# Spreading the zero reads of an edge gather over 3200 rows in a graph network kernel

### Which function is being tuned?

```python
def _L0_gnn_ref(x, edge_index, ...):
    def sage_conv(x, edge_index, W_l, b_l, W_r, num_segments):
        src, dst = (edge_index[0], edge_index[1])
        agg = jax.ops.segment_sum(x[src], dst, num_segments=num_segments)
        return agg @ W_l.T + b_l + x @ W_r.T
    ...
def _L1_gnn_ref(...):        # three convolutions, hidden size 128
    def _gcn_conv(x, src, dst, norm, W, b, n_nodes):
        h = x @ W
        msg = h[src] * norm[:, None]
        out = jax.ops.segment_sum(msg, dst, num_segments=n_nodes)
        return out + b
    ...
def _L2_gnn_ref(...):
    w_e = (eh @ en2_w.T + en2_b).reshape(-1, D, D)     # a 32x32 matrix for each edge
    for _ in range(STEPS):                             # 6 steps
        msg = jnp.einsum('ei,eio->eo', out[src], w_e)
        agg = jax.ops.segment_sum(msg, dst, num_segments=n_nodes) + conv_bias
        m = jax.nn.relu(agg)
        h = _gru_cell(m, h, gru_wih, gru_whh, gru_bih, gru_bhh)
        out = h
    return out
# _L3_gnn_ref: two relational layers of the same pattern
h = jnp.maximum(_layernorm(x, axis=-1), 0.0)
x = x + _L0_gnn_ref(h, edge_index, ...)
...
```

### What was edited?

`last_of` no longer starts as all zeros: the first value of each pair starts as the number of a zero row behind the sums, one number for 32 nodes (3200 rows for 102,400 nodes), made by a scan from 1.0 with a base for each group of 32 partitions. `table` and `table4` get 1024 rows of 128 (of 4 x 128) at their end, zeroed at the start from `scan`; their 4096 quarter rows hold the 3200. Degrees stay 0 and the gathers are the same instructions.

```diff
--- before.py
+++ after.py
@@ -267,8 +267,11 @@
     def dram(name, shape, dt=F32):
         return nc.dram_tensor(name, shape, dt, kind="Internal").ap()
 
-    table = dram("table", (1 + EC, P))
-    table4 = dram("table4", (2 + EC, T, P))
+    NO_RUN = (EC + 2) * T
+    SPARE = NODES // P
+    ZERO_ROWS = P * (-(-SPARE // P) + 1)
+    table = dram("table", (1 + EC + ZERO_ROWS, P))
+    table4 = dram("table4", (1 + EC + ZERO_ROWS, T, P))
     last_of = dram("last_of", (NODES, 2))
     x_sp = dram("x_sp", (2, P, EC))
     d_sp = dram("d_sp", (2, P, EC))
@@ -305,6 +308,7 @@
         s_root, s_newton = one("s_root"), one("s_newton")
         s_set, s_pset, s_aset = one("s_set_dve"), one("s_set_pe"), one("s_set_act")
         s_table, s_nodes, s_scat, s_end4 = one("s_table"), one("s_nodes"), one("s_scat"), one("s_end4")
+        s_spare, SPARE_STEPS = s_pairs, T + 4
         s_tg = [one("s_tg0"), one("s_tg1")]
         s_sc = [one("s_sc0"), one("s_sc1")]
 
@@ -400,6 +404,9 @@
         deg_wide = [[ring[2 + k][:, u * WB:u * WB + WB] for u in SPACES] for k in (0, 1)] + [[blocks4[:, 2 * k + u, :] for u in SPACES] for k in (0, 1)]
         conv_first, conv_joined = [w[1], w[2]], [w[3], w[4]]
         conv_second = [[ring[4 + k][:, u * WB:u * WB + WB] for u in SPACES] for k in (0, 1)]
+        spare_base = sb("spare_base", [P, 1])
+        spare_ones, spare_ramp = ring_all[:, 0:SPARE], ring_all[:, SPARE:2 * SPARE]
+        spare_pairs = ring_all[:, 2 * SPARE:4 * SPARE]
         carry4, carry_in, one_run = sb("carry4", [P, T]), sb("carry_in", [P, T]), sb("one_run", [P, T])
         run_len, run_none, quarter_of = sb("run_len", [P, 1]), sb("run_none", [P, 1]), sb("quarter_of", [P, 1])
         idx_first_run = sb("idx_first_run", [P, 1], I32)
@@ -547,10 +554,12 @@
                 sp.dma_start(idx[k][:], ins[name]).then_inc(s_idx, 16)
 
             sp.wait_ge(s_set, 1)
-            sp.dma_start(last_of.rearrange("(p n) two -> p (n two)", p=P), scan[:, 0:NODES * 2 // P]).then_inc(s_start, 16)
+            sp.wait_ge(s_spare, SPARE_STEPS)
+            sp.dma_start(last_of.rearrange("(p n) two -> p (n two)", p=P), spare_pairs).then_inc(s_start, 16)
+            sp.dma_start(table[EC + 1:EC + 1 + ZERO_ROWS, :].rearrange("(p n) f -> p (n f)", p=P), scan[:, 0:ZERO_ROWS]).then_inc(s_start, 16)
+            sp.dma_start(table4[EC + 1:EC + 1 + ZERO_ROWS].rearrange("(p n) t f -> p (n t f)", p=P), scan[:, 0:T * ZERO_ROWS]).then_inc(s_start, 16)
             sp.dma_start(table[0:1, :], scan[0:1, 0:P]).then_inc(s_start, 16)
             sp.dma_start(table4[0:1].rearrange("a t f -> a (t f)"), scan[0:1, 0:T * P]).then_inc(s_start, 16)
-            sp.dma_start(table4[EC + 1:EC + 2].rearrange("a t f -> a (t f)"), scan[0:1, 0:T * P]).then_inc(s_start, 16)
 
             def tables(name):
 
@@ -855,7 +864,7 @@
 
             q = p_["T_setup"]
             pool.wait_ge(s_set, 18)
-            pool.wait_ge(s_start, 64)
+            pool.wait_ge(s_start, 80)
 
             def body(i, par, j):
                 ready(pool, "tab_rm", par, q.n("tab_rm", par, j))
@@ -885,7 +894,7 @@
 
             def fetch_pairs(i, par, j):
 
-                pool.wait_ge(s_pairs, i + 1)
+                pool.wait_ge(s_pairs, SPARE_STEPS + i + 1)
                 settle(pool)
                 fetch(i, idx["src"], slot[par], last_of, lambda k: pair_slot[par][:, k, :], s_tg[par], slots[0], 1, 0)
             pool.sem_inc(s_pairs, 2)
@@ -1858,7 +1867,7 @@
                 stored(act, "st_d", par, p_["T_setup"].last("st_d", par) + 1)
             nodes("N_early", 0, EARLY)
             q = p_["ENDS"]
-            act.wait_ge(s_pairs, EB + 2)
+            act.wait_ge(s_pairs, SPARE_STEPS + EB + 2)
 
             def body(i, par, j, q=q):
                 spent(act, "ends_bc", par, q.n("ends_bc", par, j))
@@ -2366,11 +2375,20 @@
 
             v.memset(n_var[:], 1.0)
             v.memset(scan[:], 0.0).then_inc(s_set, 1)
+            v.memset(spare_ones, 1.0).then_inc(s_spare, 1)
+            v.memset(spare_pairs, 0.0).then_inc(s_spare, 1)
+            for t in range(T):
+                v.memset(spare_base[quarter_rows(t), :], float(NO_RUN + t * SPARE - 1)).then_inc(s_spare, 1)
+            dve.wait_ge(s_spare, T + 2)
+            v.tensor_tensor_scan(spare_ramp, spare_ones, spare_ones, spare_base[:], ALU.mult, ALU.add).then_inc(s_spare, 1)
+            dve.wait_ge(s_spare, T + 3)
+            v.tensor_copy(spare_pairs.rearrange("p (k two) -> p k two", two=2)[:, :, 0:1], spare_ramp.rearrange("p (k a) -> p k a", a=1)
+                          ).then_inc(s_spare, 1)
             dve.wait_ge(s_bd, 16 * 2 * T)
             v.tensor_tensor(keep[:], h[0][:].bitcast(I32), h[1][:].bitcast(I32), ALU.is_equal).then_inc(s_set, 1)
             dve.wait_ge(s_set, 2)
             v.tensor_tensor_scan(first[:], keep[:], keep[:], 1.0, ALU.min, ALU.min).then_inc(s_set, 1)
-            dve.wait_ge(s_start, 64)
+            dve.wait_ge(s_start, 80)
             dve.wait_ge(s_set, 3)
             v.tensor_tensor_scan(scan[:, 1:EC + 1], keep[:], keep[:], 0.0, ALU.mult, ALU.add).then_inc(s_set, 1)
             dve.wait_ge(s_const, 16 * 10)
@@ -2413,7 +2431,7 @@
             for c in range(LANES):
                 stored(dve, "st_out", c, EARLY)
             q = p_["ENDS"]
-            dve.wait_ge(s_pairs, EB + 2)
+            dve.wait_ge(s_pairs, SPARE_STEPS + EB + 2)
             settle(dve)
 
             def body(i, par, j, q=q):
```

### What did one profiled run look like?

The page is one execution under the profiler, slowest core; times in us unless marked ns, Lnnn a source line. Parts: engine busy times, 40 slices in busy tenths (PEclk is TensorE's granted clock), DMA queues, the critical chain, the costliest instruction groups (busy, mean ns, idle before and its releaser), DMA issues.

```text
span 8954.2 us, 71237 instructions
## 1 busy us (share of the span) xinstructions
PE 5729.3 (64%) x21165; PEld 2596.0 (29%) x21165; DVE 4685.7 (52%) x6907; ACT 2485.9 (28%) x4074; POOL 3311.6 (37%) x3604
## 2 busy tenths in 40 slices
PE   2728577834346855566666667675674589999950
PEld 1303333412223321222222222222353444444420
DVE  4415222312344556677786868684374546666640
ACT  1406222311112321111111111112321156666640
POOL 3770445265564543253534344343404300000026
PEclk9859677866555877688887878787787889999985
DMA  2000244477787867788887878795202100000000
GB/s 74 9 2 9 75 158 142 186 51 76 79 92 129 164 152 247 230 239 250 216 259 206 265 197 260 204 259 105 38 2 22 7 14 15 15 15 15 10 18 19
DMA packets 556165, 1012.61 MB, mean 113 GB/s; under 512 B 100880, under 2 KB 294692, under 8 KB 555398
## 3 DMA queue, kind: packets, MB, share of 16 engines
q1 hardware_dynamic: 449094, 949.91, 29.9%
q0 software_dynamic: 106688, 58.16, 17.3%
HBM read 804.42 MB, written 203.67 MB: 113 GB/s over the span
## 4 chain that ended last, share of the span: by engine, by line
PE 35%; issue 16%; DMA 14%; DVE 14%; another core or an unknown queue 11%; ACT 6%; POOL 3%; SPq 2%; DVEq 0%; POOLq 0%; ACTq 0%
PE ps L987 5%; DMA gathered<-table,idx_slot 4%; DMA ring<-net 4%; PE ps L1375 4%; DMA blocks<-net 4%; PE ps L1049 3%; PE ps L1137 2%; PE ps L1138 2%; DVE ring L2177 2%; PE ps L1142 2%; POOL gathered L852 1%; POOL out_dram L971 1%; PE ps L1110 1%; DVE ring L2219 1%
## 5 line engine op out<-in xcount | busy, mean ns | idle before, releaser
L852 POOL DMA_INDIRECT gathered<-table,idx_slot x2156 | 2100.4, 974 | 1587.5 <-DVE ring L2177 844.2
L2177 DVE TENSOR_TENSOR ring<-ring,ps 128x1024 f32<-128x1024 f32 (+2 forms) x1008 | 1072.9, 1082 | 456.9 <-DMA ring<-net 372.7
L1049 PE MATMUL ps<-ring,mats 128*32 128x512 f32 (+2 forms) x4032 | 711.2, 655 | 389.1 <-DVE ring L2177 316.4
L987 PE MATMUL ps<-mats,w 128*128 128x128 f32 x1324 | 301.7, 374 | 645.9 <-DVE w L2689 249.4
L987 PE MATMUL ps<-mats,gathered 128*128 128x128 f32 x1029 | 218.5, 356 | 569.9 <-DMA gathered<-table,idx_slot 489.5
L966 POOL COPY idx_slot<-idx_run_end 128x16 int32<-128x16 int32 (+2 forms) x14 | 2.7, 195 | 1564.5 <-SPq L834 1546.6
L1375 PE MATMUL ps<-w,en 128*128 128x512 f32 (+2 forms) x896 | 444.3, 650 | 141.9 <-issue 54.2
L845 POOL COPY idx_slot<-idx_row 128x16 int32<-128x16 int32 (+2 forms) x154 | 32.2, 209 | 1283.0 <-SPq L566 1040.0
L2244 DVE SCALAR_TENSOR_TENSOR x_block<-ps,bias,blocks 128x512 f32<-128x512 f32 x300 | 224.7, 749 | 501.5 <-PE ps L1142 378.6
L1142 PE MATMUL ps<-ring,wts 128*128 128x512 f32 x600 | 339.0, 648 | 156.9 <-ACT blocks L1742 152.3
L2443 DVE TENSOR_SCALAR ring<-ps,en2b 128x512 f32<-128x512 f32 (+2 forms) x224 | 152.7, 684 | 520.9 <-PE ps L1375 252.6
(11 more groups left out here) (296 smaller groups left out, 11981.6 us busy)
## 6 DMA issues: line engine op xcount, KB each, us to landing
ring<-net SPq DMA_DIRECT2D x792, 512.0 KB
blocks<-net SPq DMA_DIRECT2D x264, 512.0 KB
net<-ring SPq DMA_DIRECT2D x176, 512.0 KB
gathered<-table,idx_slot POOLq DMA_INDIRECT x2352
ring<-net SPq DMA_DIRECT2D x144, 256.0 KB
table<-w SPq DMA_DIRECT2D x143, 256.0 KB
ring<-d_sp SPq DMA_DIRECT2D x100, 256.0 KB
x_sp<-x_block SPq DMA_DIRECT2D x79, 256.0 KB
```

Of the source, the lines that this page charges most:

```text
L852: pool.indirect_dma_start(dests(k), None, rows, bass.IndirectOffsetOnAxis(ap=dst[:, k:k + 1], axis=0)).then_inc(done, 16)
L987: last = nc.tensor.transpose(dst[:, k * P:k * P + P], src[:, k * P:k * P + P], mat["ident"])
L1049: last = mm(message[t * D:t * D + D, 0:wd(i)], adders[2 * m + c], ring[slot][:, c * wd(i):(c + 1) * wd(i)], start=(m == 0 and c == 0), sto ...
L2177: v.tensor_tensor(pair, pair, state, ALU.mult).then_inc(sig["pr"][S_], 1)
```

### How fast was the old version?

| | us |
|---|---|
| median of 3 runs | 9016.76 (9015.01 to 9021.98) |
| profiled execution, span | 8954.2 |
| PE / DVE / ACT / POOL busy | 5729.3 / 4685.7 / 2485.9 / 3311.6 |

### What was predicted before the run?

It took P1 to P3 as bound by gathers and the message passes as slowed by DMA waits; 180 + 25 + 240 + 25 - 10 = 460 us gained, likeliest 8,560 us, range 8,340 to 8,820.

### What happened to the run time?

The edit saved 3.6% of the run time.

The kernel went from 9015.89 to 8698.51 us (medians of four runs each), 317 us less: ratio 0.9639, 95% interval 0.9619 to 0.966.

A forecast was written before the change was run, and what follows sets the result against it.

The forecast's parts named there:

- The cause: Gathers of message sums: packets of 484 ns in P1, against 62 in P0, because about 78% of sources read row 0.
- The stated way to slower: Dense 128-byte table reads themselves are dear, not the one row: time 9,040 us; chance of slower 0.04.
- 240 us for the freed engine time: P5 to P10: gather packets from 235 to about 62 ns free 17% of the engines' time, 40 us each pass.
- The low end of the range: 8,340 us: all DMA waits of the message passes go, and they come down to VectorE's 300 us or so.
- 60 us each for P1, P2 and P3: P1 is bound by its gathers, 328 us against GpSimd's 255; P2 and P3 gain the same, 180 us together.
- P4: 25 us expected: P4 gains only 25 us, as TensorE is busy for most of its time.
- P11 and P12: 25 expected: P11 and P12, with lighter traffic, gain 25 us together.
- The start: 10 us expected: VectorE waits for 2.5 MB of zero writes before overwriting their source: 10 us lost; the ramp falls into idle time.

### Why was the prediction right in its range and wrong in its parts?

The stages in what follows: the kernel gathers in passes. P0 gathers rows of x; P1 to P3 gather message sums from `table` and load no edge matrices; P4 gathers 512-byte rows; the message passes P5 to P10 also stream 512 KB tiles of edge matrices; P11 and P12 come last, P12 with the work on the nodes behind it. A packet is one transfer of a DMA queue.

**The cause was read rightly.** The prediction was that the gathers' packets, eight times as long when reading the sums as when reading x, were long because some 78% of the gathered rows are the same 128 bytes. With all of the new kernel in place but one common zero row in use, it took 1.0009 of the time before (0.9987 to 1.003) and its packets 498 ns in P1; with 3200 rows 0.9639 and 64 ns. So the reads of one row are the cause of the 317 us, as far as that interval tells. The stated way to slower, that dense 128-byte reads are dear in themselves, is refuted by the same pair. It was not a busy memory either: in P1 before, with packets at 488 ns, the core moved 60 GB/s, and in P8 after, with packets at 41 ns, 263 GB/s. The Trainium skill (HBM Reference, Latency) gives 0.2 us for an access on average and 2 us at high load; this trace shows 966 ns for a data packet of eight rows at a load of 60 GB/s, with one row wanted by most.

**Where the time came from: the message passes, by shared DMA engines.** The prediction gave P5 to P10 240 us for the freed engine time; they gave 298 us, 32 in P5 and 265.5 in P6 to P10. That the engines are the path is shown by the loads of edge matrices: with these cut to a quarter, P6 to P10 took 2018.4 us with one common row and 2015.2 with 3200, a difference of 3.2 in place of 265.5. Nor were the loads slowed in the memory: their packets took 120 ns each in P8 before and 123 after. The slow gathers held the 16 engines for 20% of the time that the 512 KB loads wanted, and a block took 33.7 us; it takes 28.4 after. This agrees with the Trainium skill (DMA: Bandwidth & Descriptors, Issuing engines are not separate DMA queues), by which DMAs of all issuing engines run on the same 16 and interleave. After the change little is left there: with quarter loads the passes still take 403 us each, against 415. The term was too small in the main because it took the passes for shorter than they were. Its 40 us a pass, set without a sum, were 10% of a 400 us stretch taken for one pass; but five of the passes took 470 us and P5 556, 2,899 us in all, of which 10% are 290. How the waits would fall it did not foresee: in P8 the gathers and edge loads in the chain that ended last fell from 167 us to 67, of which 55 showed in the pass. The low end of the range rests on the same reading: it took VectorE's pace in a pass as 300 us, but VectorE worked 350 us in P8, and with quarter loads the passes stopped at 403.

**The step that failed: 60 us each for P1, P2 and P3.** The prediction took these passes for bound by their gathers. Of the 73 us by which P1 (taken as 328 us) lay over the 255 us that GpSimd needs to issue its gathers, it put 60 down to slow packets. Measured, the three gave 19 us in sum between the two traces (10.4, -3.2 and 12.1), 28.8 us between the kernels with one and with 128 rows, 20.5 of them in P3, and 27 between the two with quarter loads; P1 took 318.3 us with packets of 498 ns and 319.5 with packets of 62. Two things were missed. The first is that GpSimd's issue covers gathers only while they are issued: P1's ran over 286 us before, then 36 us passed until the first of P2, while the last sums were made and landed; 255 + 36 leave 31 of the pass's 322 us, not 73. The second is that the pace of the blocks was GpSimd's already. The starts of blocks in P1 before:

```profile
1812.50 0.20 POOL L845 COPY idx_slot<-idx_row 128x16 int32<-128x16 int32 x1
1833.20 0.20 POOL L845 COPY idx_slot<-idx_row 128x16 int32<-128x16 int32 x1
1853.90 0.20 POOL L845 COPY idx_slot<-idx_row 128x16 int32<-128x16 int32 x1
1885.98 0.28 POOL L845 COPY idx_slot<-idx_row 128x16 int32<-128x16 int32 x1 [11.39 <-PE ps L987]
1907.08 0.20 POOL L845 COPY idx_slot<-idx_row 128x16 int32<-128x16 int32 x1
```

and after:

```profile
1847.03 0.20 POOL L854 COPY idx_slot<-idx_row 128x16 int32<-128x16 int32 x1
1867.78 0.20 POOL L854 COPY idx_slot<-idx_row 128x16 int32<-128x16 int32 x1
1892.53 0.20 POOL L854 COPY idx_slot<-idx_row 128x16 int32<-128x16 int32 x1 [3.67 <-remote]
1915.99 0.20 POOL L854 COPY idx_slot<-idx_row 128x16 int32<-128x16 int32 x1 [2.60 <-remote]
1936.72 0.21 POOL L854 COPY idx_slot<-idx_row 128x16 int32<-128x16 int32 x1
```

Full blocks came 20.7 us apart where nothing held them, 16 gathers of 1.25 us and the copy, before as after; the longer intervals hold a wait, which by the code is one for a free buffer (11.39 us for PE before; 3.67 and 2.60 us after, whose end the profile does not name). Fast packets did not end these waits: over the eleven full blocks of P1 they come to 32 us before and 27 after, as the sum of what each interval has over 20.7 us. All gathers of P1 took 286.0 us before and 280.7 after. The queue took 59% of the engines' time in P1, other queues 15%, so the engines were not full. That long packets then only land later, and that the two buffers absorb it, fits this but is not shown; 58% of the chain of P1 before is waiting that the profile does not name. In P3, where the loads and stores of other queues brought the share to 0.82, the change gave 12 to 20 us.

**Smaller terms.** P4: 25 us expected; 19, 8 and 17 measured in three pairs of traces (before and after, one and 128 rows, both with quarter loads). P11 and P12: 25 expected; none in P11, and P12 with the node work was 19 us longer, in the other two pairs 18 and 9 us. With four rows, on another chip and with no trace of one row beside them, this stretch took 1875.9 and 1885.8 us, less than any of these. So whether the change costs something there is open. P0, ahead of any gather from `table`, was 35 us longer between the two traces, 1 us longer in the second pair and 18 us shorter in the third: scatter, and of the size by which the 282 us between the traces fall short of the 317 between the medians.

**The start: 10 us expected, none lost.** The prediction put down 10 us for VectorE's wait until the zero rows are written, and nothing for making the new row numbers (the ramp). VectorE's new work and its scans in the kernel after (start, duration), and the issue of the largest write of zeros:

```profile
10.43 1.88 DVE L2383 TENSOR_TENSOR_SCAN ring<-ring,spare_base 128x800 f32<-128x800 f32 x1
12.35 0.58 DVE L2385 COPY ring<-ring 128x800 f32<-128x800 f32 x1
51.24 6.69 DVE L2388 TENSOR_TENSOR keep<-h 128x6272 bf16<-128x6272 int32 x1 [38.32 <-DMA h<-in_dst_before_fm_dram]
57.97 13.22 DVE L2390 TENSOR_TENSOR_SCAN first<-keep 128x6272 uint8<-128x6272 bf16 x1
71.31 13.23 DVE L2393 TENSOR_TENSOR_SCAN scan<-keep 128x6272 f32<-128x6272 bf16 x1
...
55.96 1.23 SPq L560 DMA_DIRECT2D table<-scan  x1
```

and in the kernel before the last of these scans:

```profile
71.37 13.23 DVE L2375 TENSOR_TENSOR_SCAN scan<-keep 128x6272 f32<-128x6272 bf16 x1
```

The ramp ran at 10 to 13 us, in idle time, as expected. The scan that overwrites the source of the zeros began at 71.31 us, against 71.37: another scan of 13.22 us lies between the issue of the writes and it, and covers them. The prediction had taken the wait as exposed without looking at what ran ahead of it.

In all, between the two traces: P1 to P3 gave 19 us of the 180 expected, P4 19 of 25, P5 to P10 298 in place of 240, P11 and P12 lost 18 in place of gaining 25, and P0 lost 35, together 282 us; between the medians it was 317, where 460 were expected. The one large error is the first term. It and the message passes, which gave more than expected, err in opposite ways, and that they cancel in part is luck.

### What carries over to other kernels?

When many indices of a gather fall on one default row, look at the time of its queue's packets and compare with another gather of the same shape from scattered rows; a few copies of the default row, four in this kernel, give back nearly all, and copies far apart gave 47 us more than neighbours. To turn freed DMA time into kernel time, ask stage by stage whether the engines were full there: 16 points of share were worth 53 us in a pass that streams 512 KB tiles at a share of 0.82, and 51 points at most 10 us, in a second pair of traces nothing, in one whose share was 0.74 and whose gathers came mostly at the pace of the issuing engine. When you subtract an issue floor from a stage, add the turnover between stages first.

### What did the runs show of the hardware?

A gather packet of eight 128-byte rows took 966 ns when most reads wanted one row, and 119 ns with 3200 in its place, at the same size and count. The effect is not in proportion: the mean packet in P1 took 498 ns with one row, 66 with four far apart, 73 with four in one 512-byte stretch, 62 with 128, 64 with 3200. An account that would fit, not tested, is a waiting line at the row that forms only near its limit: P1 has about 0.78 x 25,088 = 19,600 such reads in 286 us, one each 14.6 ns, as an estimate. In the message passes, with 512 KB loads on the other queue, the mean packet took 88 ns with four neighbours and 53 with four far apart, against 43 with 3200; why is open.
